# Attention kernel: q/k operands and projections in f16 pairs, three operand sets, projections two heads ahead

## The chip, the cores and the metric

One Trainium2 core runs the whole program in one launch. The metric is the device time of one execution in microseconds. Five engines work side by side, each with its own in-order queue: TensorE (PE), VectorE (DVE), ScalarE (ACT), GpSimd (POOL) and SyncE (SP), which only issues DMAs here. They hand work to each other by semaphores, and an instruction that waits holds up everything behind it on its engine.

## The reference

There are 8 batches of 1024 tokens with 256 features. For each batch the kernel computes an attention block and then, over all 8192 tokens together, a routed expert block:

```python
h = layernorm(x) * (1 + ca) + sa                     # ca, sa, ga ... from silu(c) @ wmod
q, k, v = einsum('bpv,havn->bhapn', h, w_qkv)        # 16 heads of 64
attn = softmax(q @ k.T / 8)                          # 1024 x 1024 for each head
x = x + ga * (concat(attn @ v) @ w_o)
h = layernorm(x) * (1 + cb) + sb
x = x + gb * experts(h)                              # 8 experts, top 512 tokens of each
```

Everything is in float32. The kernel reaches that accuracy with split operands, a high part and a low part that is the rest.

## The kernel before, in words

`attention_phase` handles the 128 pairs (batch, head) one after the other, one *slot* each; slot g is head t = g mod 16 of batch g // 16. The change lies wholly in this phase. `ffn_phase`, behind it, is untouched.

Within slot g, for that head:

- **scores(g, j)**, j = 0 to 7: one tile of 128 keys by 1024 queries. Four matmuls of 512 columns in fp32r: two of `k_hl` (high and low part of k, 64 rows each) with `q_hh` (high part of q twice), and two of `k_h1` (high part of k, and a row of ones) with `q_lc` (low part of q, and the row with the negated maxima). The result lies in `st_ps`, of which there are two.
- ScalarE then takes `exp_tile` (L614, `st_ps` to `prob`, a ring of 4) and `phi_tile` (L620, the f16 high part `p_hi`); GpSimd takes `low` (L500, the f16 rest `p_lo`).
- **max_tile(g+1, i)**, i = 0 to 7: two matmuls of 512 columns for the row maxima of the next head. They write the two halves of `max_ps`, and VectorE reduces each half (`reduce_max`, L734). A half can be written again only when it is reduced: `max_tile` waits on `max_red`. After tile 7 VectorE reduces once more (`negate`, L738), TensorE turns the result into a row (`max_row`, L1025), and ScalarE copies that row into `q_lc` (`crow`, L588).
- **weighted(g-1, p)**, p = 0 to 3: `p_hi` and `p_lo` of the head before with its values, 32 matmuls of 129 and 65 columns into the single bank `pv_ps`. VectorE empties it (`collect`, L747 and L748) before the next one may start, by the wait on `pv_ev`. GpSimd scales the result (`scale_pair`, L508).
- **the fills of `ms_ps`**, a single bank that all the small products share: `project` (P, halves 0 and 1: q and k of one head), `values` (V), `turn_heads` (T), `project_out` (O), `turn_norm` (L), `turn_h2` (H) and `router_logits` (G). `fill_no` numbers them in TensorE's order, and each waits on `ms_free` until the fill before it was read out. A P half is read by ScalarE (`high_q` L580, `high_k` L584: the high parts) and then by VectorE (`lows` L717, L719: the low parts). A V fill is read by ScalarE (`value_high`, L594) and then VectorE (`value_low`, L727).

The order in each queue is written out by hand in the loops over g. In slot g TensorE runs: scores 0 and 1, W0 (short for `weighted` 0), P(g+1, half 1), scores 2, W1, scores 3, max 0, T, W2, max 1, scores 4, V, max 2, W3, max 3, scores 5, max 4, scores 6, max 5, O, max 6, scores 7, max 7, P(g+2, half 0), max_row. The q/k sets are double buffered (`g % 2`). SP duplicates the high parts with DMAs: `double_q` twice, and `double_k` once a head. The weights `wqk` come from HBM for each head in float32; `h_t` and `wv_sb` are float32 too.

Not every slot has every fill. V stands in slots t = 1 to 12, and two of them each in t = 15 and t = 0; L in t = 14; H in 9 and 13; G in 11 and 15; T and, from batch 1 on, O in every slot.

Of the kernel before, what the change touches and what calls it, by code (L numbers as in the profile page):

```python
# [21 lines left out]
def build_kernel(nc, x, w_qkv, w_o, router_w, router_b, w1, b1, w2, b2, c, wmod, out, topk):  # L22
# [21 lines left out]
    mods_dram = nc.dram_tensor("mods_dram", (B, 4 * D), F32, kind="Internal").ap()  # L44
    gate_dram = nc.dram_tensor("gate_dram", (B, D), F32, kind="Internal").ap()
# [15 lines left out]
def attention_phase(nc, k):  # L61
# [3 lines left out]
    x_t, out_t, rows_t, mods_dram, gate_dram = k["x_t"], k["out_t"], k["rows_t"], k["mods_dram"], k["gate_dram"]  # L65
    w_qkv, w_o, router_w, router_b, c, wmod = k["w_qkv"], k["w_o"], k["router_w"], k["router_b"], k["c"], k["wmod"]
# [27 lines left out]
    def values_first(g):  # L94
        b, t = divmod(g, H)
        if 1 <= t <= 12:
            return 4 * b + (t - 1) // 4 + 1, (t - 1) % 4
        if t == 15 and b + 1 < B:
            return 4 * (b + 1), 0
        if t == 0 and b > 0:  # L100
            return 4 * b, 2
        return None

    def values_second(g):
        b, t = divmod(g, H)
        if t == 15 and b + 1 < B:
            return 4 * (b + 1), 1
        if t == 0 and b > 0:
            return 4 * b, 3
        return None  # L110

    def next_norm(g):
        b, t = divmod(g, H)
        return b + 1 if t == 14 and b + 1 < B else None
# [13 lines left out]
    def number_fills():  # L128
# [6 lines left out]
        number("P", 1, 0)  # L135
        for g in range(G):
            if g + 1 < G:
                number("P", g + 1, 1)
            if turned_early(g) is not None:
                number("T", turned_early(g), 1)  # L140
            if next_norm(g):
                number("L", next_norm(g), 0)
            if values_first(g):
                number("V", *values_first(g))
            if next_norm(g):
                number("L", next_norm(g), 1)
            if routed(g):
                number("H", *routed(g), 0)
            if values_second(g):
                number("V", *values_second(g))  # L150
            if routed(g):
                number("H", *routed(g), 1)
            if next_norm(g):
                number("L", next_norm(g), 2)
                number("L", next_norm(g), 3)
            if projected_out(g):
                number("O", *projected_out(g))
            if logits_of(g):
                number("G", *logits_of(g))
            if turned_late(g) is not None:  # L160
                number("T", turned_late(g), 0)
            if g + 2 < G:
                number("P", g + 2, 0)
# [3 lines left out]
    with ExitStack() as ctx:  # L167
# [17 lines left out]
        v_scale = sb("v_scale", [PART, 1], F32)  # L185
# [18 lines left out]
        wqk = [sb(f"wqk{u}", [PART, KT, 2, N], F32) for u in range(2)]  # L204
        wv_sb = sb("wv_sb", [PART, KT, H, N], F32)
# [3 lines left out]
        h_t = sb("h_t", [PART, KT, P], F32)  # L209
        h2_t = sb("h2_t", [PART, KT, QH * PART], F32)  # L210
        q_hh = [sb(f"q_hh{u}", [PART, P], F32R) for u in range(2)]
        q_lc = [sb(f"q_lc{u}", [PART, P], F32R) for u in range(2)]
        k_hl = [sb(f"k_hl{u}", [PART, P], F32R) for u in range(2)]
        k_h1 = [sb(f"k_h1{u}", [PART, P], F32R) for u in range(2)]
# [10 lines left out]
        wmod_sb = view(p_lo, 0, KT * 6 * D).rearrange("p (t m) -> p t m", t=KT)  # L225
        mods = view(p_hi, 0, 4 * D).rearrange("p (m d) -> p m d", m=4)[0:B]
# [44 lines left out]
        wqk_ld = [sem(f"wqk_ld{u}") for u in range(2)]  # L271
        high_ok = sem("high_ok")
        q_dup = [[sem(f"q_dup{u}{h}") for h in range(2)] for u in range(2)]
        k_dup = [sem(f"k_dup{u}") for u in range(2)]
# [4 lines left out]
        crow_ok = sem("crow_ok")  # L279
# [45 lines left out]

        def freed(*key):
            return 2 * fill_no[key] + 2
# [5 lines left out]
        def _(sp):  # L333
# [7 lines left out]
            def load_wqk(g):  # L341
                u, t = g % 2, g % H
                if g >= 2:
                    sp.wait_ge(ms_full, filled("P", g - 2, 1))
                for a in range(2):
                    sp.dma_start(wqk[u][:, :, a, :],
                                 w_qkv[t, a].rearrange("(t p) n -> p t n", p=PART)).then_inc(wqk_ld[u], 16)

            def double_q(g, h):
                u = g % 2  # L350
                sp.wait_ge(high_ok, 4 * g + 2 * h + 1)
                sp.dma_start(q_hh[u][N:2 * N, half_cols(h)].bitcast(F32),
                             q_hh[u][0:N, half_cols(h)].bitcast(F32)).then_inc(q_dup[u][h], 16)

            def double_k(g):
                u = g % 2
                sp.wait_ge(high_ok, 4 * g + 4)
                sp.dma_start(k_h1[u][0:N, :].bitcast(F32), k_hl[u][0:N, :].bitcast(F32)).then_inc(k_dup[u], 16)
# [38 lines left out]
            load_wqk(0)  # L397
            load_x(0)
            load_wqk(1)
            for t in range(KT):  # L400
                sp.dma_start(wv_sb[:, t], w_qkv[:, 2, t * PART:(t + 1) * PART, :].rearrange("h p n -> p h n")).then_inc(wv_ld, 16)
# [3 lines left out]
            double_q(0, 0)  # L405
            double_q(0, 1)
            double_k(0)
            sp.wait_ge(mods_st, 32)
            load_gate(0)
            for g in range(G):  # L410
                b, t = divmod(g, H)
                if g + 1 < G:
                    double_q(g + 1, 0)
                if g + 2 < G:
                    load_wqk(g + 2)
# [21 lines left out]
                if g + 1 < G:  # L437
                    double_q(g + 1, 1)
                    double_k(g + 1)
# [10 lines left out]
        def _(pool):  # L450
# [9 lines left out]
            wv_flat = wv_sb[:].rearrange("p t h n -> p (t h n)")  # L460
# [78 lines left out]

            inv_std1(0)  # L540
            pool.wait_ge(bound_ok, 1)
            nc.gpsimd.tensor_tensor(v_scale[:], top_w[:], minus_half[:, 0:1], ALU.pow).then_inc(bound_pow, 1)
            for g in range(G):
                b, t = divmod(g, H)
                for j in range(NQ):
# [6 lines left out]
                    if g > 0 and 1 <= j <= 4:  # L552
                        scale_pair(g - 1, j - 1)
                    if t in (5, 6) and b + 1 < B and 1 <= j <= 4:
                        norm_row(b + 1, (t - 5) * QH + j - 1)
# [10 lines left out]
                if t == 13:  # L566
# [7 lines left out]
        def _(act):  # L574
            act.wait_ge(const_ld, 16 * N_CONST)
            nc.scalar.activation(sig_t[:], c_t[:], ACT.Exp, scale=-1.0).then_inc(c_exp, 1)

            def high_q(g, h):
                act.wait_ge(ms_full, filled("P", g, h))
                nc.scalar.activation(q_hh[g % 2][0:N, half_cols(h)], ms_ps[0:N, :], ACT.Copy).then_inc(high_ok, 1)  # L580

            def high_k(g, h):
                act.wait_ge(ms_full, filled("P", g, h))
                nc.scalar.activation(k_hl[g % 2][0:N, half_cols(h)], ms_ps[N:2 * N, :], ACT.Copy).then_inc(high_ok, 1)  # L584

            def crow(g):
                act.wait_ge(crow_mm, g + 1)
                nc.scalar.activation(q_lc[g % 2][N:N + 1, :], max_ps[0:1, :], ACT.Copy).then_inc(crow_ok, 1)  # L588

            def value_high(gi, f):  # L590
                act.wait_ge(ms_full, filled("V", gi, f))
                if gi >= 2:
                    act.wait_ge(pv_mm, 4 * HG * (gi - 1))
                nc.scalar.activation(v_all[gi % 2][:, 2 * f:2 * f + 2, :, 0:N],  # L594
                                     ms_ps[:].rearrange("p (k h n) -> p k h n", k=2, n=N), ACT.Copy).then_inc(vhi_ok, 1)

            def heads_turned(pg, half):
                act.wait_ge(ms_full, filled("T", pg, half))
                nc.scalar.activation(heads_t[:, pg % NP, half_cols(half)], ms_ps[:], ACT.Copy).then_inc(ms_free, 2)
# [5 lines left out]
            def exp_tile(n):  # L605
# [8 lines left out]
                nc.scalar.activation(prob[:, n % RB, :], st_ps[n % 2][:], ACT.Exp, scale=SCALE).then_inc(exp_ok, 1)  # L614
# [6 lines left out]

            for h in range(2):
                high_q(0, h)
                high_k(0, h)
            for f in range(4):
                value_high(0, f)
            high_q(1, 0)
            crow(0)
            high_k(1, 0)
            act.wait_ge(mods_st, 32)  # L630
            for g in range(G):
                n = g * NQ
# [1124 lines left out]
```

## Time and profile before

| | us |
|---|---|
| median of three runs | 3972.87 (3967.13 to 3973.17) |
| the profiled execution | 3978.41 |
| its span, first to last instruction | 3976.70 |
| TensorE busy in the span | 3721.9 (94%) |
| GpSimd busy | 2818.8 (71%) |
| ScalarE busy | 2787.8 (70%) |
| VectorE busy | 2361.7 (59%) |

Slot 0 begins about 88 us into the span, the last slot ends at about 3564, and the expert block follows. The mark of a slot used below is the `crow` instruction of ScalarE (L588), one for each head at the end of each slot. TensorE's busy time counts a matmul from its start to its modelled end. Matmuls overlap, so what one costs is read from the distance between starts, not from its duration.

### The profile page before, as it was taken

The page shows a single profiled execution, that of the slowest core. Times are in us where ns is not written, and L with a number is a line of the kernel's source. Part 1 is how long each engine was busy: PE and PEld are TensorE (multiplying, and loading weights), DVE is VectorE, ACT ScalarE, POOL GpSimd, SP SyncE. Part 2 cuts the span into 40 slices and gives each one's busy share as a digit, 9 for nine tenths or more (in the row PEclk, how much of TensorE's full clock was granted, in tenths as well). Part 3 has the DMA queues.
Part 4 walks back from the last instruction along what each step waited for, and adds up shares of the span by engine and source line. Part 5 has one row for each costly group of instructions (what it writes and reads, how often), then busy time and mean ns, then how long its engine had stood idle before and what let it go on. Part 6 is the DMA issues. An engine that isn't in the chain of part 4 may idle for free. (4 is left out here: it accounts for less than half of the span.)

```text
span 3976.7 us, 73904 instructions
## 1 busy us (share of the span) xinstructions
PE 3721.9 (94%) x29129; PEld 2729.3 (69%) x29129; DVE 2361.7 (59%) x4646; ACT 2787.8 (70%) x3156; POOL 2818.8 (71%) x2102
## 2 busy tenths in 40 slices
PE   6999999999999999999999999999999999993687
PEld 3667777777777777777777777777777777772566
DVE  4656666555665565565665565656655566556564
ACT  1777777777777777777777777777777777760354
POOL 1787768886787668786787668876888668760464
PEclk7999999999999999999999999999999999995898
DMA  2111111111111111111111111111111111103253
GB/s 54 43 24 36 34 46 29 46 38 36 33 34 41 36 43 33 45 35 48 29 30 49 28 46 29 46 40 42 30 49 29 34 29 30 49 26 72 61 136 67
DMA packets 192944, 167.45 MB, mean 42 GB/s; under 512 B 106832, under 2 KB 162648, under 8 KB 192608
## 3 DMA queue, kind: packets, MB, share of 16 engines
q1 hardware_dynamic: 184928, 150.12, 15.1%
q0 software_dynamic: 7680, 12.72, 1.6%
q8 instruction: 226, 3.70, 0.4%
q14 instruction: 110, 0.90, 0.1%
HBM read 74.13 MB, written 21.29 MB: 24 GB/s over the span
## 5 line engine op out<-in xcount | busy, mean ns | idle before, releaser
L500 POOL TENSOR_TENSOR p_lo<-prob,p_hi 128x1024 f16<-128x1024 f32 x1020 | 2170.6, 2138 | 864.9 <-ACT p_hi L620 864.6
L734 DVE TENSOR_REDUCE row_max<-max_ps 128x1 f32<-128x512 f32 x2048 | 1313.1, 683 | 325.2 <-PE max_ps L1018 311.3
L614 ACT ACTIVATE prob<-st_ps 128x1024 f32<-128x1024 f32 x1024 | 1042.3, 1018 | 572.0 <-PE st_ps L1041 568.9
L620 ACT ACTIVATE p_hi<-prob 128x1024 f16<-128x1024 f32 x1024 | 1082.7, 1057 | 88.8 <-ACT prob L614 1.9
L1018 PE MATMUL max_ps<-k_hl,q_hh 128*128 128x512 f32 x2048 | 800.7, 455 | 36.6 <-DVE row_max L734 19.9
L1033 PE MATMUL st_ps<-q_hh,k_hl 128*128 128x512 f32 x2048 | 704.9, 435 | 0.0
L1041 PE MATMUL st_ps<-q_lc,k_h 128*128 128x512 f32 x2048 | 629.9, 399 | 17.7 <-ACT q_lc L588 0.5
L1066 PE MATMUL pv_ps<-v_all,p_hi 128*128 128x129 f16 x8144 | 633.0, 221 | 2.5 <-ACT p_hi L620 2.3
L717 DVE TENSOR_TENSOR q_lc<-ms_ps,q_hh 64x512 fp32r<-64x512 f32 x256 | 174.7, 683 | 748.5 <-ACT k_hl L584 748.5
L1066 PEld LDWEIGHTS pv_ps<-v_all,p_hi 128*128 128x128 f16 x8144 | 474.8, 98 | 123.0 <-issue 102.5
L1018 PEld LDWEIGHTS max_ps<-k_hl,q_hh 128*128 128x128 f32 x2048 | 358.2, 190 | 245.9 <-DVE row_max L734 136.3
L996 PE MATMUL ms_ps<-h_t,wqk 128*128 128x512 f32 x1024 | 504.1, 616 | 5.7 <-DVE k_hl L719 3.2
L1041 PEld LDWEIGHTS st_ps<-q_lc,k_h 128*128 128x128 f32 x2048 | 375.2, 188 | 147.8 <-issue 69.4
L1033 PEld LDWEIGHTS st_ps<-q_hh,k_hl 128*128 128x128 f32 x2048 | 359.9, 189 | 119.5 <-issue 59.2
L1075 PE MATMUL pv_ps<-v_all,p_lo 128*128 128x65 f16 x8144 | 415.0, 193 | 5.4 <-POOL p_lo L500 4.9
L1075 PEld LDWEIGHTS pv_ps<-v_all,p_lo 128*128 128x128 f16 x8144 | 342.8, 97 | 7.0 <-POOL p_lo L500 7.0
L747 DVE TENSOR_REDUCE pv_sum<-pv_ps 128x128 f32<-128x256 f32 x509 | 215.2, 423 | 180.8 <-PE pv_ps L1075 176.5
L996 PEld LDWEIGHTS ms_ps<-h_t,wqk 128*128 128x128 f32 x1024 | 188.6, 194 | 143.6 <-issue 127.5
L1004 PE MATMUL ms_ps<-wv_sb,h_t 128*128 128x256 f32 x1024 | 247.5, 385 | 0.0
L987 PE MATMUL ms_ps<-wo_sb,heads_t 128*128 128x256 f32 x944 | 225.6, 382 | 7.5 <-DVE v_all L727 2.7
L1004 PEld LDWEIGHTS ms_ps<-wv_sb,h_t 128*128 128x128 f32 x1024 | 197.6, 193 | 31.9
L580 ACT ACTIVATE q_hh<-ms_ps 64x512 fp32r<-64x512 f32 x256 | 149.2, 583 | 99.9 <-PE ms_ps L996 96.9
(230 smaller groups left out, 3224.3 us busy)
## 6 DMA issues: line engine op xcount, KB each, us to landing
q_hh<-q_hh SPq DMA_DIRECT2D x256, 128.0 KB, 2.2
k_h<-k_hl SPq DMA_DIRECT2D x128, 256.0 KB, 2.9
wqk<-in_L_attn_w_qkv_dram SPq DMA_DIRECT2D x256, 64.0 KB, 2.1
w_sb<-in_L_ffn_w_dram SPq DMA_DIRECT2D x16, 1024.0 KB, 6.4
xin<-in_L_attn_inputs_dram SPq DMA_DIRECT2D x8, 1024.0 KB, 6.1
wo_sb<-in_L_attn_w_o_dram SPq DMA_DIRECT2D x16, 512.0 KB, 4.7
x_sb<-in_L_attn_inputs_dram SPq DMA_DIRECT2D x16, 512.0 KB, 4.4
out_dram<-x_sb SPq DMA_DIRECT2D x16, 512.0 KB, 4.7
```

What stands on the lines that cost most here:

```text
L500: nc.gpsimd.tensor_tensor(p_lo[:, n % RP, :], prob[:, n % RB, :], p_hi[:, n % RP, :], ALU.subtract).then_inc(plo_ok, 1)
L614: nc.scalar.activation(prob[:, n % RB, :], st_ps[n % 2][:], ACT.Exp, scale=SCALE).then_inc(exp_ok, 1)
L620: nc.scalar.activation(p_hi[:, n % RP, :], prob[:, n % RB, :], ACT.Copy).then_inc(phi_ok, 1)
L734: nc.vector.tensor_reduce(row_max[:, i, h:h + 1], max_ps[:, half_cols(h)], AX.X, ALU.max).then_inc(max_red, 1)
L987: mm = nc.tensor.matmul(ms_ps[:, 0:D], heads_t[:, a * (NP // 2) + i, tile_cols(q)], wo_sb[:, a, i, :], start=(i == 0), stop=(i == NP // 2 ...
L996: mm = nc.tensor.matmul(ms_ps[:], wqk[g % 2][:, kt].rearrange("p a n -> p (a n)"), h_t[:, kt, half_cols(h)], start=(kt == 0), stop=(kt == ...
L1004: mm = nc.tensor.matmul(ms_ps[:, i * HG * N:(i + 1) * HG * N], h_t[:, kt, tile_cols(2 * f + i)], wv_sb[:, kt, (gi % 4) * HG:(gi % 4 + 1) * ...
L1018: mm = nc.tensor.matmul(max_ps[:, half_cols(h)], q_hh[u][:, tile_cols(i)], k_hl[u][:, half_cols(h)], start=True, stop=True)
L1033: nc.tensor.matmul(st_ps[j % 2][:, half_cols(h)], k_hl[g % 2][:, tile_cols(j)], q_hh[g % 2][:, half_cols(h)], start=True, stop=False)
L1041: mm = nc.tensor.matmul(st_ps[j % 2][:, half_cols(h)], k_h1[g % 2][:, tile_cols(j)], q_lc[g % 2][:, half_cols(h)], start=False, stop=True)
L1066: nc.tensor.matmul(o, p_hi[:, (n + kb) % RP, tile_cols(q)], v_all[gi % 2][:, kb, g % HG, 0:VHI], start=(kb == 0), stop=False)
L1075: mm = nc.tensor.matmul(o[:, 0:VLO], p_lo[:, (n + kb) % RP, tile_cols(q)], v_all[gi % 2][:, kb, g % HG, 0:VLO], start=False, stop=(kb == N ...
```

## The change

Operands: `q_hh`, `q_lc`, `k_hl`, `k_h1` become float16, with three sets each (`QB = 3`). Weights, `h` and the projections become f16 pairs. A projection half is three products (high with high, low with high, high with low), that is 6 matmuls of 512 columns where 2 float32 ones stood, each of which is 2 instructions. A V fill becomes 12 f16 matmuls of 256 columns, where 8 instructions of float32 stood. The f16 weights are made once at the start, stored to `w16_dram`, and come from there as one DMA a head. Powers of two (`scales`, `inverse`) keep the parts in range, so `exp_tile` and `value_high` take a scale from a tile, and `lows` and `value_low` become `scalar_tensor_tensor`. SP issues four copies of 64 rows a head, in `copy_out`. The row of maxima is copied in two halves, one by ScalarE and one by VectorE.

Order: both halves of P are for the head two slots ahead, and `max_tile` starts at once in the slot. `project_out` is cut in two around `max_row`. L moves to t = 13, V of the next batch to t = 14 and 15 (one each) and t = 0 (two), `scale_wo` from t = 13 to t = 14. In slot g TensorE now runs: scores 0, max 0, T (odd g), scores 1, P(g+2, 0), max 1, W0, scores 2, max 2, H0, W1, scores 3, H1, max 3, P(g+2, 1), scores 4, max 4, W2, L0, second V, max 5, W3, L1, scores 5, V, L2, max 6, scores 6, max 7, L3, T (even g), G, scores 7, first half of O, max_row, second half of O.

```diff
@@ start-up (ScalarE, VectorE, SP) @@
+            for kt in range(KT):
+                nc.scalar.activation(w16_all[:, :, 0, kt, :], wqk_raw[:, kt]..., ACT.Copy, scale=scales[:, 1:2])
+            nc.scalar.activation(wv_hi[:], wv_raw, ACT.Copy, scale=scales[:, 1:2]).then_inc(wv_ok, 1)
...
+            sp.wait_ge(w16_lo, 2)
+            load_w16(0)
+            load_w16(1)
+            sp.dma_start(w16_dram..., w16_all...).then_inc(w16_st, 16)
@@ SP @@
-            def double_q(g, h):
-            def double_k(g):
+            def copy_out(g, h):
+                u, cols = g % QB, half_cols(h)
+                sp.wait_ge(high_ok, 4 * g + 2 * h + 2)
+                sp.dma_start(q_hh[u][N:2 * N, cols], q_hh[u][0:N, cols]).then_inc(qk_ld[u][h], 16)
+                sp.dma_start(k_h1[u][0:N, cols], k_hl[u][0:N, cols]).then_inc(qk_ld[u][h], 16)
@@ ScalarE, slot g: order after the change @@
+                exp 0, T (odd), phi 0, exp 1, high(g+2, 0), phi 1, exp 2, phi 2, H0, exp 3, H1, phi 3,
+                high(g+2, 1), exp 4, phi 4, L0, second V, L1, exp 5, phi 5, V high, L2, exp 6, phi 6,
+                L3, T (even), exp 7, crow (half), phi 7
@@ VectorE, slot g @@
+                reduce_max(g + 1, 0)
+                reduce_max(g + 1, 1)
+                collect(g - 1, 0)
+                lows(g + 2, 0)
+                reduce_max(g + 1, 2)
+                collect(g - 1, 1)
+                reduce_max(g + 1, 3)
+                lows(g + 2, 1)
+                reduce_max(g + 1, 4)
+                collect(g - 1, 2)
...
+                reduce_max(g + 1, 5)
+                collect(g - 1, 3)
...
+                value_low(*values_first(g))
...
+                reduce_max(g + 1, 6)
+                reduce_max(g + 1, 7)
...
+                negate(g + 1)
+                add_bias(*logits_of(g))
+                crow(g + 1)
+                add_out(*projected_out(g))
@@ VectorE, lows @@
-                nc.vector.tensor_tensor(q_lc[u][0:N, half_cols(h)], ms_ps[0:N, :],
-                                        q_hh[u][0:N, half_cols(h)].bitcast(F32), ALU.subtract)
+                nc.vector.scalar_tensor_tensor(out=q_lc[u][0:N, cols], in0=ms_ps[0:N, :], scalar=QK_BACK,
+                                               in1=q_hh[u][0:N, cols], op0=ALU.mult, op1=ALU.subtract)
@@ TensorE, project @@
-                for kt in range(KT):
-                    mm = nc.tensor.matmul(ms_ps[:], wqk[g % 2][:, kt]..., h_t[:, kt, half_cols(h)], ...)
+                for i, (part, rows) in enumerate(((0, h_hi), (1, h_hi), (0, h_lo))):
+                    for kt in range(KT):
+                        mm = nc.tensor.matmul(ms_ps[:], w16[g % 2][:, part, kt, :], rows[:, kt, half_cols(h)], ...)
@@ GpSimd: h_lo for each L fill; scale_pair 2 and 3 both after low 4 @@
+            def norm_low(b, i):
+                pool.wait_ge(hhi_ok, b * (2 * KT) + i + 1)
+                nc.gpsimd.tensor_tensor(h_lo[:, kt, half_cols(h)], h_mod[:, i % 2], h_hi[:, kt, half_cols(h)], ALU.subtract)
```

The lines under "order after the change" and "VectorE, slot g" give the new order of the calls with their conditions left out.

## Rows read from the trace of the kernel before

**Rows 1.** The page, its first part: busy us, share and instructions of each engine.

```profile
PE 3721.9 (94%) x29129; PEld 2729.3 (69%) x29129; DVE 2361.7 (59%) x4646; ACT 2787.8 (70%) x3156; POOL 2818.8 (71%) x2102
```

**Rows 2.** Windows: length, busy us of PE, PEld, DVE, ACT, POOL, PEclk, DMA, GB/s.

```profile
56.00:83.00 27.00, 19.98 (x49) 13.33 (x50) 13.05 (x21) 2.39 (x4) 0.00 (x0) 0.69 0.05 12
1000.00:2000.00 1000.00, 981.12 (x7922) 718.86 (x7922) 602.10 (x1189) 757.23 (x850) 768.16 (x576) 1.00 0.15 38
```

**Rows 3.** Timeline of ScalarE, the slot marks: start us, duration us, what.

```profile
532.42 1.01 ACT L588 ACTIVATE q_lc<-max_ps 1x1024 fp32r<-1x1024 f32 x1
...
971.82 1.01 ACT L588 ACTIVATE q_lc<-max_ps 1x1024 fp32r<-1x1024 f32 x1
...
998.37 1.01 ACT L588 ACTIVATE q_lc<-max_ps 1x1024 fp32r<-1x1024 f32 x1
...
1351.68 1.01 ACT L588 ACTIVATE q_lc<-max_ps 1x1024 fp32r<-1x1024 f32 x1
...
1383.89 1.01 ACT L588 ACTIVATE q_lc<-max_ps 1x1024 fp32r<-1x1024 f32 x1
```

**Rows 4.** Timeline of TensorE in slot 44, matmuls alone (weight loads left out).

```profile
1281.62 0.61 PE L1066 MATMUL pv_ps<-v_all,p_hi 128*128 128x129 f16 x8
1282.07 0.41 PE L1075 MATMUL pv_ps<-v_all,p_lo 128*128 128x65 f16 x8
1282.31 0.71 PE L1018 MATMUL max_ps<-k_hl,q_hh 128*128 128x512 f32 x2
1282.86 0.63 PE L1033 MATMUL st_ps<-q_hh,k_hl 128*128 128x512 f32 x2
1283.33 0.62 PE L1041 MATMUL st_ps<-q_lc,k_h 128*128 128x512 f32 x2
1283.79 1.89 PE L1004 MATMUL ms_ps<-wv_sb,h_t 128*128 128x256 f32 x8
...
1295.61 1.88 PE L996 MATMUL ms_ps<-h_t,wqk 128*128 128x512 f32 x4
1297.42 0.61 PE L1025 MATMUL max_ps<-ident_bf,neg_max 128*1 128x128 bf16 x8
```

**Rows 5.** Timeline of slot 34, the hand-overs between the engines.

```profile
1004.40 0.57 ACT L580 ACTIVATE q_hh<-ms_ps 64x512 fp32r<-64x512 f32 x1
...
1005.00 0.59 ACT L584 ACTIVATE k_hl<-ms_ps 64x512 fp32r<-64x512 f32 x1
...
1005.62 0.68 DVE L717 TENSOR_TENSOR q_lc<-ms_ps,q_hh 64x512 fp32r<-64x512 f32 x1 [1.69 <-ACT k_hl L584]
...
1006.34 0.70 DVE L719 TENSOR_TENSOR k_hl<-ms_ps,k_hl 64x512 fp32r<-64x512 f32 x1
...
1007.07 0.42 DVE L747 TENSOR_REDUCE pv_sum<-pv_ps 128x128 f32<-128x256 f32 x1
...
1015.13 0.63 PE L1041 MATMUL st_ps<-q_lc,k_h 128*128 128x512 f32 x2
...
1015.79 1.03 ACT L614 ACTIVATE prob<-st_ps 128x1024 f32<-128x1024 f32 x1 [2.40 <-PE st_ps L1041]
...
1016.91 1.06 ACT L620 ACTIVATE p_hi<-prob 128x1024 f16<-128x1024 f32 x1
...
1017.87 1.01 ACT L614 ACTIVATE prob<-st_ps 128x1024 f32<-128x1024 f32 x1
```

**Rows 6.** Groups by line, whole span: busy us, mean ns, idle before.

```profile
L734 DVE TENSOR_REDUCE row_max<-max_ps 128x1 f32<-128x512 f32 x2048 | 1313.1, 683 | 325.2 <-PE max_ps L1018 311.3
...
L972 PE MATMUL ms_ps<-rw_sb,h_t 128*128 128x8 f32 x224 | 27.3, 257 | 2.1 <-DVE x_sb L754 0.6
...
L711 DVE TENSOR_SCALAR h_t<-ms_ps,mod_t 128x512 f32<-128x512 f32 x32 | 25.8, 807 | 9.0 <-PE ms_ps L958 9.0
```

**Rows 7.** Timeline of the start-up.

```profile
10.04 5.41 SPq L401 DMA_DIRECT2D wv_sb<-in_L_attn_w_qkv_dram  x2
...
42.89 3.78 PE L996 MATMUL ms_ps<-h_t,wqk 128*128 128x512 f32 x4 [0.97 <-DVE h_t L711]
```

More of the change, by code:

```diff
@@ L278, in attention_phase @@
         crow_mm = sem("crow_mm")
-        crow_ok = sem("crow_ok")
+        crow_ok = [sem(f"crow_ok{h}") for h in range(2)]
         st_mm = sem("st_mm")
@@ new lines, in _ @@
+            power_of_two(scales[:])
+            step(nc.vector.tensor_scalar(scales[:, 0:2], scales[:, 0:2], 2.0 ** -30, 2.0 ** 30, ALU.max, ALU.min))
+            step(nc.vector.tensor_scalar(scales[:, 2:3], scales[:, 2:3], 2.0 ** -14, 2.0 ** 15, ALU.max, ALU.min))
+            step(nc.vector.reciprocal(inverse[:], scales[:, 0:2]))
+            step(nc.vector.tensor_scalar(inverse[:], inverse[:], 1.25, None, ALU.mult))
+            power_of_two(inverse[:])
+            step(nc.vector.tensor_tensor(both[:], inverse[:, 0:1], inverse[:, 1:2], ALU.mult))
@@ new lines, in _ @@
+            nc.vector.tensor_tensor(v_back[:], both[:], scales[:, 2:3], ALU.mult).then_inc(scale_ok, 1)
+            step(nc.vector.tensor_scalar(qk_unit[:], both[:], 1.0 / QK_BACK, None, ALU.mult))
+            nc.vector.scalar_tensor_tensor(out=exp_scale[:], in0=qk_unit[:], scalar=SCALE, in1=qk_unit[:],
+                                           op0=ALU.mult, op1=ALU.mult).then_inc(scale_ok, 1)
+            nc.vector.tensor_scalar(mod_h[:], mod_t[:], scales[:, 0:1], None, ALU.mult).then_inc(scale_ok, 1)
@@ L861, in _ @@
                 value_low(0, f)
-            lows(1, 0)
+            for h in range(2):
+                lows(1, h)
+            crow(0)
             for g in range(G):
@@ L866, in _ @@
                 more = g + 1 < G
-                if g > 0:
-                    collect(g - 1, 0)
+                if more:
+                    reduce_max(g + 1, 0)
                 if b + 1 < B:
@@ L993, in project @@
                 if h == 0:
-                    pe.wait_ge(wqk_ld[g % 2], 32 * (g // 2 + 1))
-                for kt in range(KT):
-                    mm = nc.tensor.matmul(ms_ps[:], wqk[g % 2][:, kt].rearrange("p a n -> p (a n)"), h_t[:, kt, half_cols(h)],
-                                          start=(kt == 0), stop=(kt == KT - 1))
+                    pe.wait_ge(w16_ld[g % 2], 16 * (g // 2 + 1))
+                if g % H == 0:
+                    pe.wait_ge(hlo_ok, (g // H) * (2 * KT) + KT * (h + 1))
+                for i, (part, rows) in enumerate(((0, h_hi), (1, h_hi), (0, h_lo))):
+                    for kt in range(KT):
+                        mm = nc.tensor.matmul(ms_ps[:], w16[g % 2][:, part, kt, :], rows[:, kt, half_cols(h)],
+                                              start=(i == 0 and kt == 0), stop=(i == 2 and kt == KT - 1))
                 mm.then_inc(ms_full, 1)
```

513 lines of the change are left out of this document (295 added, 218 removed).

## Prediction

> **What bounds the kernel now.** I read the first part of the page first, then the windows, then the marks of the slots, and last TensorE's own timeline. The page says that TensorE is busy 94% of the span and the three others 59 to 71% [rows 1]; in the loop, 981 us of 1000 at full clock, 1.00 granted [rows 2]. That reads as an engine with nothing left to give, and it overstates the case. The timeline shows what a matmul occupies, from start to start [rows 4]. The two fp32r matmuls of 512 columns of one kind start 0.46 to 0.47 us before the next kind, so each takes 0.23 us, though it is shown as lasting 0.4 or more. A score tile (1282.86 to 1283.79) is 0.93 us. A max tile (1282.31 to 1282.86) is 0.55 behind an f16 burst, and 0.46 otherwise by the same 0.23. Half a W is 0.69 (1281.62 to 1282.31), so a W of 32 matmuls is 1.39. A P half, four instructions, is 1.81 or a little less (1295.61 to 1297.42), max_row 0.53. A V fill's 8 instructions of 256 columns are shown to last 1.89, of which the last 0.2 is tail: 1.7, and an O fill is of the same form.
>
> The marks give the slots [rows 3]. Sixteen slots last 971.82 - 532.42 = 439.4 us. The ordinary one that begins at 971.82 lasts 26.55. The one of t = 15 that begins at 1351.68 lasts 32.2. With the durations above, an ordinary slot holds 8 x 0.93 (scores) + 8 x 0.48 (max) + 4 x 1.39 (W) + 2 x 1.75 (P) + 1.7 (V) + 1.7 (O) + 0.44 (T, my value for four 128-column matmuls, a quarter of an O's columns) + 0.53 = 24.7 us of TensorE work. So about 1.8 us of a slot is waiting already.
>
> **TensorE's work after.** A 512-column fp32r matmul takes 0.23 us. The f16 rate is seen in W: 8 x 129 columns in 0.45 us (1281.62 to 1282.07) is 0.44 ns a column, so 0.22 us for 512 [rows 4]. The change of type therefore gives the 48 score and max matmuls almost nothing; bounds are 0 (f16 as fp32r) and 0.02 each, and I take 0.22. What is saved is float32: a P half becomes 6 x 0.22 = 1.32 (0.4 less), a V fill 12 x 0.11 = 1.32 (0.4 less). The new slot: scores 7.04, max 3.52, W 5.56, P 2.64, V 1.32, O 1.7, T 0.44, max_row 0.53 = 22.75 us. If TensorE had no wait, that would be 3.8 us less a slot.
>
> The Trainium skill, in "TensorE: Matmul & The Clock Gate", section "Back-to-back issue gap", gives about 131 ns per matmul for a sustained N = 512 stream, and N/2.4 + 2.5 ns for an isolated one. The rows agree with the second. By the first a score tile would be 0.52 us; rival 4 below is of that kind.
>
> **Two chains in the new order.** I laid the four queues of an ordinary slot side by side. Hand-over times come from slot 34 [rows 5]. An exp starts 0.2 us after the last score matmul's place is used up (the pair starts at 1015.13, takes 0.46, exp 1015.79). Exp to phi is 1.12, phi to the next one 0.96, together 2.08. The two high copies take 0.60 + 0.59, lows follow 0.03 later and take 0.72 + 0.73 = 1.45 until the next VectorE instruction starts. A collect is 0.42 and a short reciprocal, 0.5 together. A reduce is 0.68 [rows 6]; back to back its starts lie about 0.6 apart, my value from the 0.08 by which successive VectorE instructions overlap. A wake of TensorE costs 0.1.
>
> *First chain, behind P half 1.* VectorE's queue has reduce 3, **lows(g+2, 1)**, reduce 4, collect 2. These lows wait for the two high copies, which stand in ScalarE's queue behind exp 3 and phi 3. W3 needs `pv_ps` emptied by collect 2, and max 5 needs reduce 4. From the end of scores 3: 0.2 + 2.08 + 1.19 + 0.03 + 1.45 + 1.2 (reduce 4) + 0.5 (collect 2) + 0.1 = 6.75 us until W3 may start. TensorE's own work in between is max 3, P half 1, scores 4, max 4, W2, max 5: 0.44 + 1.32 + 0.88 + 0.44 + 1.39 + 0.44 = 4.9. It waits 1.85. In the kernel before, lows also wait on these copies, but no reduce that TensorE is near stands behind them: the max tiles begin after scores 3.
>
> *Second chain, behind V.* value_low stands ahead of reduce 6; it waits for value_high, behind exp 5 and phi 5. Max 7 needs the halves that reduce 6 frees. From the end of scores 5: 0.2 + 2.08 + 0.6 + 0.03 + 0.6 + 0.68 + 0.1 = 4.3 us to the first half of max 7. TensorE has V, max 6, scores 6 = 1.32 + 0.44 + 0.88 = 2.65. It waits 1.65, and the second half comes 0.6 instead of 0.22 later, another 0.4: 2.05.
>
> Everything else is covered. Negate is ready within scores 7 and the first O half. The row of maxima lands during the second O half, ScalarE's 1.0 us copy being cut to about 0.55 (the 512-column copies of rows 5 take 0.57). If O's cover were gone, as in batch 0, up to 0.9 comes back. The copies of `copy_out` have most of a slot before max 0 needs them, and `load_w16` waits only on a P of the slot before; SP's other waits in the same places are for O, H and stores that are done one slot earlier. The third set is what allows this: it removes no wait of its own in the present slot. GpSimd (768 us of 1000 [rows 2]) keeps its 8 subtractions and stays under the slot on average.
>
> So an ordinary slot is 22.75 + 1.85 + 2.05 = 26.65 us against 26.55. **TensorE's saving turns into waits.** With unknown costs: VectorE's `scalar_tensor_tensor` isn't timed on this shape; I take `tensor_tensor`'s price (0.68 to 0.70), bounds 0.6 (a reduce's step) and 1.0. The slot could be 26.2 to 27.5.
>
> **The uneven slots.** Before, a batch holds 439.4 - 16 x 26.55 = 14.6 us above ordinary slots, of which t = 15 alone has 32.2 - 26.55 = 5.6 [rows 3]: it has two V fills, and G stands behind O and ahead of scores 7. After: t = 0 with a second V +1.4; t = 9 with H +1.3; t = 11 and 15 with G, 16 instructions by 0.11 (0.257 is the shown mean with its tail [rows 6]) +1.7 each; t = 13 with L and H and without V +1.5, its four modulates being 0.81 each [rows 6] and largely in existing waits; slots with GpSimd's norm rows +1.2 together. That is 8.8. A batch: 16 x 26.65 + 8.8 = 435.2, so 4.2 less. Seven batches: -29. Batch 0 gains nothing (saved copies against lost O cover): 0. Slot 126 has no P at all and loses its first chain: -3.
>
> **The start-up.** Both f16 weight parts have to exist before P(0,0). SP issues six gathers of w_qkv at 2.7 us (5.41 for two [rows 7]) ahead of x, where x was issued first: x is 10 us later, half of it hidden, +5. About ten more tiny dependent VectorE steps at 0.2: +2. Two high conversions of 2048 columns, then two low ones before the first modulate, about 2 us each with two overlapped: +7; modulates then wait on their f16 high part: +1. P(0,0) starts at about 58 where it was at 42.89 [rows 7]. Then the copies of both operands precede max 0 (about +1), V is shorter (-3), and P(1,1) with its read-out is done here instead of in slot 0 (+5, -2 of it back in slot 0). Sum: +16, bounds +8 and +30.
>
> **Sum.** -29 - 3 + 16 = -16 us on the profiled execution's own 3978.4, giving 3962. The runs' median is 5.5 under that execution, so 3957; I say **3958**.
>
> **Rivals.**
>
> (1) *The waits are not there, or only one.* The windows' 98% busy and the thought that max tiles spread over the slot meet an idle VectorE (602 of 1000) speak for it. Against it is that both chains run through queue order and not through engine load. With both gone the slot is 22.75 and perhaps 0.9 for the row's hand-over, 2.9 less, 370 us: 3590. With one gone, 1.9 less, 240: 3720.
>
> (2) *Slower: the split's own VectorE step.* Lows and value_low are on both chains, three instructions a slot. At 1.0 us each instead of 0.7 the chains grow by 0.9 a slot, 115 us: 4070. It decides from 0.13 us a slot, that is 0.04 an instruction. For it: three operands and a new type. Against: all these instructions stream 512 columns and the rows show 0.68 to 0.81 for every form of that, the 0.81 (two scalars) being 0.12 more.
>
> (3) *The clock falls.* The windows show 0.69 granted between 56 and 83 us, where TensorE was busy 20 of 27 us between waits of the same kind, and 1.00 in the loop with short waits [rows 2]. Two 2 us waits a slot are nearer to the former. If the clock stood at 0.9 in the mean, TensorE's part outside the chains (some 15 us) grows by 1.7: 215 us, 4170. The Trainium skill, in "TensorE: Matmul & The Clock Gate", section "A second HAM failure mode: psum-queue depth-cycling", tells of such a loss, from short idle times between groups of matmuls; the loop's 1.00 doesn't show it so far.
>
> (4) *Matmuls in f16 stream faster than fp32r*, say at half its 0.23 us. The 36 of them that lie outside the two chains then save 0.1 each, 3.6 us a slot, 460 us: 3500. The f16 matmuls of rows 4 speak against it: 129 columns cost them 0.057 each, as many ns a column as 512 cost in fp32r. By the 131 ns of the Trainium skill ("TensorE: Matmul & The Clock Gate", section "Back-to-back issue gap") the saving would be 0.09 each.
>
> **How the numbers follow.** The forecast gets 0.62; its own range is 3890 to 4020, since 0.4 us a slot is 50 us. By itself it is faster in 0.33, same in 0.09 and slower in 0.20 of all cases. Rival 1: 0.15, rival 2: 0.16, rival 3: 0.04, rival 4: 0.03. Faster is 0.33 + 0.15 + 0.03 = 0.51, same 0.09, slower 0.20 + 0.16 + 0.04 = 0.40; the bound is 0.2%, 8 us, what a measurement of this kernel can tell. The range 3830 to 4090 holds the forecast and rival 2 and leaves about 0.2 out.
>
> **What would show it.** VectorE's lows of half 1 idle before them on ScalarE's `k_hl`, about 1.8 us a slot; W3's first weight load and max 5 waiting on VectorE; max 7 waiting 1.6 us on reduce 6; marks 26.6 us apart and 435 for 16; the first mark 16 us later. I am wrong if TensorE runs through W2, max 5, W3 without a gap, or if the marks are under 26 or over 27.3 apart.

## The result: slower by 2.9%, and the profile after

The changed kernel takes 4084.5 us (median of four runs, 4080.1 to 4089.6) against 3973.0 for the kernel before: ratio 1.0287, 95% interval 1.0274 to 1.0299. The forecast was 3958 and faster. The time lies inside the stated range of 3830 to 4090, near its upper end, and on the other side of no change. That the range holds it is no merit of the forecast: it was drawn that wide to take in rival 2, which did not happen.

First the page of the kernel after, its busy times, and the window that answers to [rows 2].

```profile
PE 3441.3 (84%) x30155; PEld 2187.6 (54%) x30155; DVE 2455.2 (60%) x4791; ACT 2843.8 (70%) x3195; POOL 2852.0 (70%) x2134
```

```profile
1000.00:2000.00 1000.00, 877.42 (x7960) 549.74 (x7957) 611.30 (x1195) 750.45 (x837) 748.65 (x558) 0.98 0.10 28
```

TensorE is busy 877 us of 1000 where it was 981: it has less to do and doesn't get through it sooner. The clock granted to it is 0.98 and no longer 1.00. The three other engines are as busy as before.

The slot marks of ScalarE answer to [rows 3]; the copy of the row is now half as long and is line 636.

```profile
1010.10 0.58 ACT L636 ACTIVATE q_lc<-max_ps 1x512 f16<-1x512 f32 x1 [0.50 <-PE max_ps L1146]
...
1037.27 0.58 ACT L636 ACTIVATE q_lc<-max_ps 1x512 f16<-1x512 f32 x1 [0.29 <-PE max_ps L1146]
...
1064.49 0.58 ACT L636 ACTIVATE q_lc<-max_ps 1x512 f16<-1x512 f32 x1 [0.50 <-PE max_ps L1146]
```

An ordinary slot is 27.2 us from mark to mark, against 26.55. All marks together divide the difference of the two spans, 111.2 us: the first mark comes 15.7 us later (103.3 against 87.6), the 127 slots between the first and the last mark take 90.3 more (3546.1 against 3455.8), and what follows the last mark takes 5.3 more.

Now the timeline of slot 34 (TensorE's matmuls, ScalarE, VectorE; weight loads and GpSimd left out): first the stretch behind P half 1.

```profile
1046.94 0.59 PE L1139 MATMUL max_ps<-k_hl,q_hh 128*128 128x512 f16 x2
...
1047.14 1.11 ACT L671 ACTIVATE prob<-st_ps,exp_scale 128x1024 f32<-128x1024 f32 x1 [0.36 <-PE st_ps L1161]
...
1047.37 1.03 PE L1115 MATMUL ms_ps<-h_hi,w 128*128 128x512 f16 x4
1048.24 0.59 PE L1115 MATMUL ms_ps<-h_lo,w 128*128 128x512 f16 x2
1048.35 1.06 ACT L677 ACTIVATE p_hi<-prob 128x1024 f16<-128x1024 f32 x1
...
1049.31 0.57 ACT L631 ACTIVATE q_hh<-ms_ps 64x512 f16<-64x512 f32 x1
...
1049.91 0.59 ACT L632 ACTIVATE k_hl<-ms_ps 64x512 f16<-64x512 f32 x1
...
1050.54 0.68 DVE L792 SCALAR_TENSOR_TENSOR q_lc<-ms_ps,q_hh 64x512 f16<-64x512 f32 x1 [1.89 <-ACT k_hl L632]
...
1051.25 0.69 DVE L794 SCALAR_TENSOR_TENSOR k_hl<-ms_ps,k_hl 64x512 f16<-64x512 f32 x1
...
1051.98 1.29 DVE L815 TENSOR_REDUCE row_max<-max_ps 128x1 f32<-128x512 f32 x2
1052.73 0.39 PE L1139 MATMUL max_ps<-k_hl,q_hh 128*128 128x512 f16 x1 [1.21 <-DVE row_max L815]
...
1053.18 0.41 DVE L828 TENSOR_REDUCE pv_sum<-pv_ps 128x128 f32<-128x256 f32 x1
1053.32 0.39 PE L1139 MATMUL max_ps<-k_hl,q_hh 128*128 128x512 f16 x1 [0.21 <-DVE row_max L815]
...
1053.73 0.63 PE L1186 MATMUL pv_ps<-v_all,p_hi 128*128 128x129 f16 x8
```

This is the first chain of the prediction, link by link. VectorE idles 1.89 us in front of L792 until ScalarE's `k_hl` copy is there. Reduce 4 (L815 at 1051.98) and collect 2 (L828) stand behind the lows. TensorE waits 1.21 us in front of max 5 and starts W3 (L1186) only at 1053.73.

Further on in the same slot, behind V:

```profile
1055.56 0.59 PE L1161 MATMUL st_ps<-q_lc,k_h 128*128 128x512 f16 x2
...
1056.19 1.11 ACT L671 ACTIVATE prob<-st_ps,exp_scale 128x1024 f32<-128x1024 f32 x1 [3.40 <-PE st_ps L1161]
...
1057.40 1.06 ACT L677 ACTIVATE p_hi<-prob 128x1024 f16<-128x1024 f32 x1
...
1058.36 0.67 ACT L643 ACTIVATE v_all<-ms_ps,v_back 128x512 f16<-128x512 f32 x1
...
1059.14 0.75 DVE L807 SCALAR_TENSOR_TENSOR v_all<-ms_ps,v_back,v_all 128x512 f16<-128x512 f32 x1 [3.31 <-ACT v_all L643]
1059.81 2.47 DVE L815 TENSOR_REDUCE row_max<-max_ps 128x1 f32<-128x512 f32 x4
...
1060.55 0.39 PE L1139 MATMUL max_ps<-k_hl,q_hh 128*128 128x512 f16 x1 [1.79 <-DVE row_max L815]
```

That is the second chain: value_low (L807) waits 3.31 us, reduce 6 comes behind it, and TensorE waits 1.79 us for max 7. Groups by line of the kernel after, to be read against [rows 6]: busy us, mean ns, idle before and releaser.

```profile
L671 ACT ACTIVATE prob<-st_ps,exp_scale 128x1024 f32<-128x1024 f32 x1024 | 1137.4, 1111 | 652.1 <-PE st_ps L1161 646.7
L1139 PE MATMUL max_ps<-k_hl,q_hh 128*128 128x512 f16 x2048 | 661.0, 384 | 409.5 <-DVE row_max L815 404.9
L1102 PE MATMUL ms_ps<-wo_sb,heads_t 128*128 128x256 f32 x944 | 278.6, 421 | 5.0 <-DVEq L787 2.6
```

TensorE's max matmuls now wait 405 us in all for VectorE's reduces, and that is without what their weight loads wait. The exp lasts 1.11 us in the mean; in the kernel before its mean was 1.02 (1.01 and 1.03 in [rows 5]), and the prediction had taken it as unchanged.

### The profile page after: what moved, and what is told of

It reads as the page before. It is cut to its first block and busy times, and to the rows that moved or that the text cites. A ratio compares the mean times of both kernels' runs of the same rounds, so it can differ in the third digit from the quotient of the medians.

```text
span 4087.9 us, 76089 instructions
## 1 busy us (share of the span) xinstructions
PE 3441.3 (84%) x30155; PEld 2187.6 (54%) x30155; DVE 2455.2 (60%) x4791; ACT 2843.8 (70%) x3195; POOL 2852.0 (70%) x2134
## 5 line engine op out<-in xcount | busy, mean ns | idle before, releaser
L671 ACT ACTIVATE prob<-st_ps,exp_scale 128x1024 f32<-128x1024 f32 x1024 | 1137.4, 1111 | 652.1 <-PE st_ps L1161 646.7
L815 DVE TENSOR_REDUCE row_max<-max_ps 128x1 f32<-128x512 f32 x2048 | 1304.9, 683 | 294.4 <-PE max_ps L1139 278.6
L1139 PE MATMUL max_ps<-k_hl,q_hh 128*128 128x512 f16 x2048 | 661.0, 384 | 409.5 <-DVE row_max L815 404.9
L1186 PE MATMUL pv_ps<-v_all,p_hi 128*128 128x129 f16 x8144 | 629.4, 220 | 8.6 <-DVE pv_inv L829 5.5
L1161 PE MATMUL st_ps<-q_lc,k_h 128*128 128x512 f16 x2048 | 628.9, 389 | 4.7 <-ACT q_lc L636 3.7
L1154 PE MATMUL st_ps<-q_hh,k_hl 128*128 128x512 f16 x2048 | 626.1, 388 | 0.0
L1139 PEld LDWEIGHTS max_ps<-k_hl,q_hh 128*128 128x128 f16 x2048 | 199.6, 98 | 717.6 <-DVE row_max L815 562.1
L1186 PEld LDWEIGHTS pv_ps<-v_all,p_hi 128*128 128x128 f16 x8144 | 500.1, 98 | 133.2 <-DVE pv_inv L829 45.6
L1161 PEld LDWEIGHTS st_ps<-q_lc,k_h 128*128 128x128 f16 x2048 | 203.0, 100 | 262.6 <-issue 18.8
L807 DVE SCALAR_TENSOR_TENSOR v_all<-ms_ps,v_back,v_all 128x512 f16<-128x512 f32 x128 | 96.4, 753 | 394.9 <-ACT v_all L643 394.9
L792 DVE SCALAR_TENSOR_TENSOR q_lc<-ms_ps,q_hh 64x512 f16<-64x512 f32 x256 | 172.2, 673 | 259.0 <-ACT k_hl L632 259.0
L1115 PE MATMUL ms_ps<-h_hi,w 128*128 128x512 f16 x1024 | 267.0, 384 | 20.5 <-ACT h_t L660 11.6
L828 DVE TENSOR_REDUCE pv_sum<-pv_ps 128x128 f32<-128x256 f32 x509 | 213.6, 420 | 112.0 <-PE pv_ps L1195 112.0
L536 POOL TENSOR_TENSOR heads<-pv_sum,pv_inv 128x128 f32<-128x128 f32 x512 | 203.2, 401 | 63.2 <-DVE pv_inv L829 63.2
L1154 PEld LDWEIGHTS st_ps<-q_hh,k_hl 128*128 128x128 f16 x2048 | 176.4, 99 | 104.1 <-issue 4.0
L1102 PEld LDWEIGHTS ms_ps<-wo_sb,heads_t 128*128 128x128 f32 x944 | 182.5, 207 | 74.7 <-issue 37.7
```

The source lines that it names most:

```text
L815: nc.vector.tensor_reduce(row_max[:, i, h:h + 1], max_ps[:, half_cols(h)], AX.X, ALU.max).then_inc(max_red, 1)
L828: nc.vector.tensor_reduce(pv_sum[:, p % 2], parts[:, :, 0:N, :], AX.X, ALU.add).then_inc(pv_ev, 1)
L1102: mm = nc.tensor.matmul(ms_ps[:, 0:D], heads_t[:, a * (NP // 2) + i, tile_cols(q)], wo_sb[:, a, i, :], start=(i == 0), stop=(i == NP // 2 ...
L1115: mm = nc.tensor.matmul(ms_ps[:], w16[g % 2][:, part, kt, :], rows[:, kt, half_cols(h)], start=(i == 0 and kt == 0), stop=(i == 2 and kt = ...
L1139: mm = nc.tensor.matmul(max_ps[:, half_cols(h)], q_hh[u][:, tile_cols(i)], k_hl[u][:, half_cols(h)], start=True, stop=True)
L1154: nc.tensor.matmul(st_ps[j % 2][:, half_cols(h)], k_hl[g % QB][:, tile_cols(j)], q_hh[g % QB][:, half_cols(h)], start=True, stop=False)
```

## Experiments

**Each of the two waits alone, and both.** Three kernels move calls in VectorE's queue and change nothing else: e1_lows_late moves `lows` of half 1 (two instructions) behind collect 2, e2_vlow_late moves `value_low` (one instruction) behind reduce 6, and e3_both_late does both.

```diff
@@ e1_lows_late @@
-                if g + 2 < G:
-                    lows(g + 2, 1)
                 if more:
                     reduce_max(g + 1, 4)
                 if g > 0:
                     collect(g - 1, 2)
+                if g + 2 < G:
+                    lows(g + 2, 1)
@@ e2_vlow_late @@
-                if values_first(g):
-                    value_low(*values_first(g))
...
                     reduce_max(g + 1, 6)
+                if values_first(g):
+                    value_low(*values_first(g))
+                if more:
                     reduce_max(g + 1, 7)
```

> One edit to the changed kernel: in VectorE's queue lows(g+2, 1) moves from between reduce 3 and reduce 4 to behind collect 2. Theory (queue order): the 1.35 us wait of max 5 and the whole wait in front of W3 of about 1.9 us a slot come from the lows that stand ahead of reduce 4 and collect 2; without them W3 waits only for collect 2, about 0.4 us. An ordinary slot falls from 27.2 to about 25.6, the kernel by 190 us to about 3895, and the half-clock stretches behind that wait get fewer. The wait in front of max 7 stays at about 2 us. Rival (VectorE or ScalarE is short of throughput): the wait reappears at max 6 or at the next fill, and the slot falls by under 0.5 us, the kernel by under 60. Rival (the clock is the cause): the same few half-clock stretches stay and the time moves by less than 50 us.

> One edit to the changed kernel: value_low of the slot's V fill moves from ahead of reduce 6 to between reduce 6 and reduce 7. Theory (queue order): max 7 no longer waits some 2.3 us; T and scores 7 wait up to 0.5 us instead. An ordinary slot falls by about 1.5 us to 25.7, the kernel by 180 us to about 3900. The wait in front of W3 stays at 1.9 us. Rival (throughput): the copy of V on ScalarE is late anyway and the wait goes over to T or to the O fill: under 0.5 us a slot, under 60 us.

> Both edits of e1_lows_late and e2_vlow_late. Theory: the gains add up until ScalarE's own 21.5 us a slot with its waits becomes the bound: ordinary slot about 24.2, kernel about 3715, faster than the kernel before by 6%; the granted clock of the loop is back at 1.00. Rival (throughput): about as the better of the two alone, 3880 or more.

Measured: e1_lows_late 3959.1 us, ratio to the kernel before 0.997 (0.9951 to 0.9989). e2_vlow_late 3881.8, ratio 0.977 (0.9754 to 0.9787). e3_both_late 3733.0, ratio **0.9403** (0.9387 to 0.9418). Against the changed kernel these are -125, -203 and -352 us.

The queue order is the cause of the two waits, and together, with what they cost in clock, they are worth 352 us. The throughput rivals fell. The ordinary slot behaves about as expected in all three: 25.6, 25.5 (26.0 where T stands late) and 23.9 (24.4 where T stands late). For e3_both_late 3715 us was expected, with ScalarE as the next bound and the clock of the loop back at 1.00. It is 3733, ScalarE still idles 362 us in front of its exps, and the clock between 1000 and 2000 us is 0.99. In e3_both_late the same place in slot 34 reads:

```profile
955.36 0.59 PE L1140 MATMUL max_ps<-k_hl,q_hh 128*128 128x512 f16 x2
955.56 0.42 DVE L828 TENSOR_REDUCE pv_sum<-pv_ps 128x128 f32<-128x256 f32 x1 [0.31 <-PE pv_ps L1196]
...
955.98 0.66 DVE L792 SCALAR_TENSOR_TENSOR q_lc<-ms_ps,q_hh 64x512 f16<-64x512 f32 x1
956.12 0.63 PE L1187 MATMUL pv_ps<-v_all,p_hi 128*128 128x129 f16 x8 [0.17 <-DVE pv_inv L829]
...
960.98 0.86 PE L1140 MATMUL max_ps<-k_hl,q_hh 128*128 128x512 f16 x2
...
962.43 0.63 PE L1095 MATMUL ms_ps<-ident,heads 128*128 128x128 f32 x4 [0.59 <-DVE v_all L807]
```

The collect (L828) now stands ahead of the lows (L792), so W3 (L1187) waits 0.17 us and max 5 not at all. Max 7 starts without a recorded wait. Of the second wait 0.59 us goes over to T. e1_lows_late alone fell short, 125 us of 190. Its ordinary slot is as expected, so the rest is in the uneven slots: t = 13 is 30.7 us and not 29.6, and t = 15 hardly changes. Its loop also stands at half clock for some 45 us more than that of the changed kernel (table below), which can explain at most 22 of the 65 us that are missing. The rest of the shortfall was not traced.

**The price of the scale from a tile.**

```diff
-ACT.Exp, scale=exp_scale[:, 0:1])
+ACT.Exp, scale=8.0)
```

> One edit to the changed kernel: the exp takes its scale as the constant 8.0, which is the value that the tile holds for these inputs, instead of from the tile. Theory: the exp goes back from 1.11 to 1.02 us; one exp lies on each of the two chains, so a slot gets 0.2 us shorter, the kernel 25 us: 4060. Rival (ScalarE is the bound by throughput): 8 x 0.09 = 0.75 us a slot, 95 us: 3990. Rival (it is not the scale that makes the exp longer): exp stays at 1.11 and nothing moves.

Measured: 4072.4 us, ratio 1.0245 (1.0225 to 1.0265), 12 us less than the changed kernel. Its group of the exp:

```profile
L671 ACT ACTIVATE prob<-st_ps 128x1024 f32<-128x1024 f32 x1024 | 1045.3, 1021 | 702.6 <-PE st_ps L1161 688.2
```

The scale from a tile does make this exp longer by 0.09 us (1111 to 1021 ns). The ordinary slot falls from 27.2 to 27.0. What the slots gain is partly lost to the clock, at half rate for 181 us of the loop and not 141. ScalarE was not the bound: its idle time in front of the exp grew by 50 us.

**The clock.** Eight matmuls without use a slot stand where TensorE waits anyway; the score tile behind them overwrites what they write.

```diff
+            def filler(g, j):
+                pe.wait_ge(exp_ok, g * NQ + j - 1)
+                for i in range(4):
+                    nc.tensor.matmul(st_ps[j % 2][:, half_cols(i % 2)], k_hl..., q_hh..., start=True, stop=True)
...
+                    filler(g, 5)
                     max_tile(g + 1, 5)
...
+                    filler(g, 7)
                     max_tile(g + 1, 7)
```

> The changed kernel with eight idle matmuls of 512 columns a slot, four ahead of max 5 and four ahead of max 7, where TensorE waits anyway; their results are overwritten by the next score tile. They are 0.86 us at each place, less than the 1.35 and 1.5 us of waiting there. Theory (part of the loss is the clock): they cost no time of their own, TensorE no longer stands idle for more than 0.8 us at a stretch, the half-clock stretches in the loop (39 of 3.4 us in the changed kernel) fall to about 10 as in the kernel before, and the kernel gets 40 us faster, 4045. Rival (the clock follows the busy slots of H, L and G and not the two waits): same number of stretches, same time within 8 us. Rival (the idle matmuls delay the real ones): slower by 50 us or more.

Measured: 4039.6 us, ratio 1.0172 (1.0155 to 1.0189): more work, and 45 us faster than the changed kernel. The stretch in front of max 5, and the window:

```profile
1038.30 1.03 PE L1160 MATMUL st_ps<-q_hh,k_hl 128*128 128x512 f16 x4
1039.68 0.39 PE L1139 MATMUL max_ps<-k_hl,q_hh 128*128 128x512 f16 x1 [0.35 <-DVE row_max L815]
```

```profile
1000.00:2000.00 1000.00, 934.61 (x8355) 572.94 (x8353) 618.71 (x1209) 760.84 (x849) 762.98 (x573) 1.00 0.10 27
```

Max 5 still waits for the same reduce, now behind four matmuls, and the ordinary slot is still 27.2 us. What changes is the granted clock, 1.00 for 0.98. So some 45 us of the changed kernel's time were the clock; between the first and the last mark alone the profiled execution is 46.6 us shorter. For how long TensorE's clock stood at its lower level of 1.2 GHz between those two marks, in the profiled executions:

| kernel | us at half clock | stretches |
|---|---|---|
| before | 29 | 8 |
| changed | 141 | 40 |
| e1_lows_late (first wait gone) | 185 | 47 |
| e2_vlow_late (second wait gone) | 49 | 14 |
| e3_both_late (both gone) | 35 | 11 |
| e4_const_scale | 181 | 53 |
| e5_filled_waits | 12 | 3 |

e5_filled_waits shows that idle time in the two places brought the clock down. The table says more: taking away the wait behind V took most of the half clock with it, and taking away the one behind P half 1 took none. In the changed kernel, of the 39 such stretches that begin between the marks, 38 begin 23.5 us or more behind a mark, and in slot 34 the wait for max 7 ends at 23.3. Why e1_lows_late and e4_const_scale have more of it than the changed kernel, with less waiting, stays open.

The full price was paid in stretches that TensorE bounds, as here in slot 47 of the changed kernel (TensorE's timeline), where the clock was at half from 1428.9 to 1432.3:

```profile
1429.48 1.91 PE L1102 MATMUL ms_ps<-wo_sb,heads_t 128*128 128x256 f32 x4
1431.32 1.01 PE L1146 MATMUL max_ps<-ident_bf,neg_max 128*1 128x128 bf16 x8
1432.26 1.15 PE L1102 MATMUL ms_ps<-wo_sb,heads_t 128*128 128x256 f32 x4
1433.25 0.59 PE L1154 MATMUL st_ps<-q_hh,k_hl 128*128 128x512 f16 x2
```

The first O half starts 1.84 us before max_row, the second 0.99 before the next score tile: the same number and kind of matmuls at half and at full clock.

**The operands without the order.** e8_old_order has the f16 operands, three sets and 64-row copies of the changed kernel, and all five queues in the order of the kernel before (P one slot ahead, max tiles from behind scores 3, VectorE and ScalarE accordingly, O whole, the row of maxima still by two engines).

> The operands of the changed kernel (f16 pairs, copies of 64 rows, three sets, halves of the row by two engines) in the order of the kernel before on all queues: P one slot ahead, max tiles from behind scores 3, O whole. Theory (the order is at fault, not the operands): slot about 25.3 against 26.55 before and 27.2 in the changed kernel, since here no reduce that TensorE is near stands behind lows; with 16 us more at the start the kernel takes about 3840. Rival (the f16 operands cost as much on ScalarE and VectorE as they save on TensorE): 3970 or more, slower than before.

Measured: 3830.6 us, ratio 0.9645 (0.9629 to 0.9662). The ordinary slot is 25.5 us:

```profile
1015.22 0.58 ACT L634 ACTIVATE q_lc<-max_ps 1x512 f16<-1x512 f32 x1
...
1040.71 0.58 ACT L634 ACTIVATE q_lc<-max_ps 1x512 f16<-1x512 f32 x1
```

So what came with the operands (f16 pairs, three sets, copies of 64 rows, the row by two engines) is worth 142 us, and the order as written takes 254 away. With the two VectorE calls moved, the new order is 98 us better than the old one (3733 against 3831).

**What else counts once the waits are gone.** Two kernels start from e3_both_late.

> e3_both_late (3733 us) with the scales of exp (8.0) and of value_high and value_low (2**-7) as constants, their values for these inputs. In the changed kernel constants for exp alone gave 12 us. Theory: with the two queue waits gone ScalarE's queue is nearer to the bound, so more of the 8 x 0.09 us a slot shows: 0.3 to 0.5 us a slot, 40 to 60 us, 3680. Rival (the slot is still set by chains with one exp each): 12 to 25 us, 3715.

> e3_both_late with the O fill in one piece ahead of max_row, as the kernel before had it, instead of one half on each side. Theory: the second half covers the copy of the row of maxima; without it the last score matmuls of the next slot's tile 0 wait about 0.5 us and ScalarE starts later, +0.4 us a slot, +50 us: 3785. Rival (one switch between f16 and f32 weights less is worth more): -0.1 us a slot, 3720.

```diff
@@ e6_late_const: constants 8.0 for exp, 2.0 ** -7 for value_high and value_low @@
@@ e7_o_whole @@
                 if projected_out(g):
                     project_out(*projected_out(g), 0)
+                    project_out(*projected_out(g), 1)
                 if more:
                     max_row(g + 1)
-                if projected_out(g):
-                    project_out(*projected_out(g), 1)
```

e6_late_const: 3701.3 us, ratio 0.9315 (0.9299 to 0.9331), 32 less than e3_both_late. That lies between the theory's 40 to 60 and the rival's 12 to 25 and decides for neither. Of the 0.75 us a slot by which the exps get shorter, 0.25 shows. (Its constants hold for these inputs only.) e7_o_whole: 3770.7, ratio 0.949 (0.9474 to 0.9506), 38 more than e3_both_late, where 50 was expected. Among its waits between 400 and 3400 us (who waited for whom: us in total, times, longest) is one that comes to 0.8 us in e3_both_late:

```profile
PEld st_ps L1162 <- ACT q_lc L636: 72.7, 115, 0.8
```

The last matmuls of the next slot's tile 0 wait 0.6 us for the copied row. The half of O behind max_row had covered it.

## Why the prediction was wrong

**Right: what each engine's order does.** The first chain was put at 6.75 us from the end of scores 3 to W3; in slot 34 scores 3 end at 1046.94 (start of the matmul behind them) and W3 starts at 1053.73: 6.79. The second was put at 4.3 us from the end of scores 5 (1055.99, where V starts) to max 7 at 1060.55: 4.56. Both waits came where they were described, and e1 to e3 show that the cause is the place of `lows` and `value_low` in VectorE's queue. Rival 1, no waits or one, fell. Rival 4, f16 at half the time of fp32r, fell too: in P above, four matmuls of 512 columns start within 0.87 us, 0.22 each. By this trace the N/2.4 + 2.5 ns of the Trainium skill ("TensorE: Matmul & The Clock Gate", section "Back-to-back issue gap") holds, and its 131 ns doesn't show. Slot 126, without a P, was put 3 us shorter and is 3.1 shorter (21.5 against 24.6). The start-up was put at +16 and the first mark comes 15.7 later; part of that hit is luck, since the same start-up in e1 to e7 puts the first mark 12.7 to 15.9 us later.

**Wrong: the size of the slot, by 0.55 us.** This is the step that failed, the term of 26.65 against 27.2. Since the forecast rested on the small difference of large terms (26.65 against 26.55), each tenth that was left out counted 13 us. About half of the 0.55 lies on the two chains, half in TensorE's work outside them:

- The exp lasts 1.11 us and not 1.02, with one on each chain: 0.18. The prediction named the new scale and gave it no cost. e4_const_scale confirms 0.09 an exp and 0.2 a slot.
- value_low starts 0.78 us behind value_high (1058.36 to 1059.14), and reduce 6 starts 0.67 behind value_low. The prediction had 0.63 and 0.6: 0.22 more on the second chain. Rival 2 was about such a growth, on the lows too; those stayed at 0.68 and 0.69. Shorter hand-overs gave 0.1 back, so the two chains grew by 0.3 together.
- O was put at 1.7 us and takes 2.1. In slot 34 each half is 1.03 and 0.97 us, read from start to start, and 0.14 passes before the first:

```profile
1062.24 0.59 PE L1161 MATMUL st_ps<-q_lc,k_h 128*128 128x512 f16 x2
1062.81 1.10 PE L1102 MATMUL ms_ps<-wo_sb,heads_t 128*128 128x256 f32 x4
1063.84 0.61 PE L1146 MATMUL max_ps<-ident_bf,neg_max 128*1 128x128 bf16 x8
1064.38 1.13 PE L1102 MATMUL ms_ps<-wo_sb,heads_t 128*128 128x256 f32 x4
1065.35 0.59 PE L1154 MATMUL st_ps<-q_hh,k_hl 128*128 128x512 f16 x2
```

The other way went the f16 matmuls of 512 columns, taken at 0.22 us: a score tile of four takes 0.86 and not 0.88, which gives about 0.15 back outside the chains. With 0.4 less 0.15 there and the 0.3 of the chains the slot is accounted for. The two halves of O are 1.94 us together (median of all slots). Whole and in the same place, in e7_o_whole, O takes 1.90; whole and in its old place ahead of max 6, in e8_old_order, 1.73. So the cut itself costs little and the place more; why the place counts is not shown. e7_o_whole is slower than e3_both_late all the same, by the wait for the row shown above.

Over 128 slots the 0.55 is about 70 us.

**Wrong: the clock.** In the likeliest case the cost of the clock was put at nothing. Rival 3 had 0.04 and was priced as a matter of the whole loop. It came true in part: 0.98 in the mean, 45 us by e5_filled_waits. The prediction had both parts in hand, the 0.69 between 56 and 83 us [rows 2] and two new waits of 2 us a slot, and treated them as a case apart. The trace agrees with the Trainium skill ("TensorE: Matmul & The Clock Gate", section "A second HAM failure mode: psum-queue depth-cycling"): short idle times between groups of matmuls brought half-clock stretches (141 us in the loop against 29), and filling them brought the clock back (12 us). Not every such wait does it: the one behind P half 1, left alone in e2_vlow_late, goes with 49 us.

**The uneven slots, which made the forecast "faster".** The ordinary slot was forecast 0.1 us longer, so the whole gain in the loop came from the term of 8.8 us a batch above ordinary slots, where the kernel before has 14.6. Measured it is 15.4 (batches 1 to 6 take 449.5 to 451.3 us, less 16 times 27.2). In e5_filled_waits, with the clock at full, it is 9.6 in the mean. So the term was nearly right, and the clock took the gain away: the half-clock stretches lie mostly in the slots of t = 9 to 11, 14, 15 and 0. Batch 0 grew by 12.1 and not by 0. Sixteen times 0.55 would be 9 of these; how the rest divides between the lost cover of O, which was named, and half-clock stretches was not measured.

In sum: +16 at the start as forecast; in the loop +90 and not -32; 5 more behind the last mark, not forecast and not tested (the half clock lasts 160 us there against 150). The missing 122 in the loop are some 70 for the slot, 45 for the clock and a small rest for uneven slots.

The forecast's likeliest case (two waits take what TensorE saved) is what happened. The error was to call it faster: the sum was 16 us on the good side, nearly every neglected cost lay on the bad side, and a gap of 0.1 us between two slots of 26.6 should have been read as "same or slower".

## To carry to other kernels

When work is moved in hand-ordered queues, walk each engine's queue once with the real durations and ask of every instruction that waits what stands behind it and who needs that. Here two VectorE calls that stood too early, `lows` and `value_low`, ate all that the faster operands brought, and moving them turned +2.9% into -6.0%. When a saving turns into waits, count a second time for the clock, since idle TensorE can lose its rate. And price every operand that changes from a constant to a tile, above all on the chain.

## What the runs showed of the hardware

- An exp over 128x1024 out of PSUM with its scale from a tile takes 1.11 us, with a constant 1.02. The 128x512 copy out of PSUM (value_high) takes 0.67 with its scale from a tile, and 0.58 with a constant (e6_late_const) or none.
- From start to start, an f16 matmul of 512 columns takes 0.22 us of TensorE, an fp32r one 0.23. What f16 saved TensorE lies mainly in the float32 products, two instructions each.
- Useless matmuls in TensorE's waits made a kernel 45 us faster, at an unchanged ordinary slot: the half clock in the loop fell from 141 to 12 us. Of the two waits it was the one in front of max 7 that most of the half clock went with (49 us with that one gone, 185 with the other gone).
